# An attention and mixture-of-experts block on one core: near maxima in one instruction, a remainder kept in PSUM, and several heads' exponentials in one PSUM bank

## Chip, cores, metric

The kernel runs on one core of a Trainium2 chip. The metric is the device time of one execution in microseconds (us). A profiled execution also has a span, from its first to its last instruction.

## What is computed

The input x is 8 blocks of 1024 tokens of 256 features. It is layer-normalised once; attention (16 heads of 16, causal, rotary embedding, a learned bias by distance) and a mixture of 8 experts (top 2) both read the result, and the output is x plus their gated product. Cut to what the change touches:

```
q = q * cos + _rotate_half(q) * sin
k = k * cos + _rotate_half(k) * sin
bias = rel_emb[buckets].transpose(2, 0, 1)[None]
scores = jnp.einsum('bhqd,bhkd->bhqk', q, k) / sqrt(HD) + bias
scores = jnp.where(causal, scores, jnp.float32(-1000000000.0))
attn = jax.nn.softmax(scores, axis=-1)
ctx = jnp.einsum('bhqk,bhkd->bhqd', attn, v)
...
x = x + s * g
```

The bias depends on the distance of query and key alone, and from a distance of 113 on it is that of the last bucket; the kernel subtracts the last bucket's value everywhere, which a softmax doesn't see, so that the bias is zero from there on.

## The kernel before

Four stages follow one another. `phase_a` normalises, routes the tokens to queues, and writes the table of the bias by distance. `phase_b` runs the experts over 136 tiles of 128 queued tokens; meanwhile SyncE loads what attention needs, the bias tables among it, one table in each turn of its loop. `phase_c` is attention, with the gathering of the experts' results beside it. `phase_d` projects the context and writes the output.

Attention works by units of 4 heads of one block of 1024 tokens: 4 units a block, 32 in all. For each unit there are two passes over the scores.

- The **maximum pass** (`maxi`, one unit ahead) has the queries on the partitions. For query tile `qt` of 128 queries TensorE writes the scores of all keys up to it into a bank of a ring of 3 (`ring`). The last 512 keys are "near" items, one head or more to a bank, what is before them "far" items: 38 items a unit (`MAXI`). VectorE reduces: for a near item of more than 256 keys a `tensor_reduce` over all but the last 256 (line 1139) and, for each head, a `tensor_tensor_reduce` over the last 256, which adds the table `biasT` and takes the maximum (line 1144; it shows as CUSTOM_DVE_ANT_0 and a read of its accumulator); for a far item a `tensor_reduce` (line 1150). The partial maxima go to 3 columns of `mp`, and line 1155 reduces these to `mx`.
- `mT` turns `mx` over on TensorE (line 1032), and VectorE splits its negative into three bf16 parts, `mpart`: a first part (line 1162), the remainder `mr` in SBUF (1164), a second part cast from it (1167), and the rest (1169). SyncE copies the parts into rows 96 to 98 of the queries' stack `qst`, so that the next scores come out with the maximum subtracted.
- The **exponential pass** has the keys on the partitions. A "piece" is one head of a key tile `kt`, at most 512 queries: TensorE writes it into one of 3 banks (`st_ps`, line 1043), VectorE adds the table `bias` to the first 256 columns where the piece begins at the diagonal (`add_bias`, line 1174), ScalarE takes the exponential into `prob` (line 1239), and the bank is free for the third piece after. There are 48 pieces a unit, 32 of them with an addition. `pv` (line 1053) multiplies by the values, 4 heads at a time, once all pieces of the key tile have their exponentials. After the last one (`last`) ScalarE copies the sums (1249), TensorE turns them over (`back`, 1062) and VectorE divides (`norm`, 1182 and 1186).

Every engine runs its list of steps in order. The list of a unit is made by `plan` from `OWN` (the pieces, with the `pv` of key tile kt-1 among the pieces of kt) and from tables that say ahead of which own step an item stands: `MAX_AT` for the 38 items, `QKT_AT` and `PROJ_AT` for the transposes of the unit two ahead and the projections of the unit three ahead (`qkT`, `proj`, which share the ring), `MT_AT`, `P1_AT`, `GATE_AT`. In `take` TensorE waits until the item three before in the ring has been read. GpSimd rotates, splits and gathers beside this.

Of the kernel before, what the change touches and what calls it, by code (L numbers as in the profile page):

```python
# [464 lines left out]
def phase_b(nc, cst, ffn, att, frow_dram, xT_dram, xs, ys, tab):  # L465

    U = 4
    with ExitStack() as ctx:  # L468
# [215 lines left out]
def phase_c(nc, att, xT_dram, ctx_dram, slots_dram, dl_dram, unused, ys, gate_dram):  # L684
# [4 lines left out]
    with ExitStack() as ctx:  # L689
# [130 lines left out]
        for kt in range(T):  # L820
            for h in range(G):
                OWN += [("piece", q, p) for q, p in enumerate(PIECES) if p[:2] == (kt, h)]
                if kt and h in (1, 2):
                    OWN += [("pv", *p) for p in [p for p in PV if p[0] == kt - 1][h - 1:h]]
# [3 lines left out]
        MAX_AT = (0, 0, 0, 0, 0, 2, 3, 3, 5, 7, 9, 10, 11, 14, 14, 16, 19, 19, 21, 24, 24, 25, 27, 29,  # L828
                  31, 32, 34, 34, 37, 38, 39, 39, 44, 44, 46, 48, 50, 51)
# [149 lines left out]
        def _(pe):  # L979
            M = nc.tensor  # L980

            def take(u, r):
# [639 lines left out]
```

## Time and profile before

| | |
|---|---|
| median of 3 runs | 2161.28 us (2161.16 to 2164.49) |
| profiled execution: time | 2161.83 us |
| profiled execution: span | 2160.1 us |
| TensorE, VectorE, ScalarE, GpSimd busy | 1805.2, 1617.4, 1046.9, 920.6 us |
| first `phase_c` maxima to the end of the last unit | 682.1 to 2055 us |

Busy time is the union of an engine's instructions. A duration in the profile covers an instruction's way through its engine; where the next one starts before it ends, the difference of the starts says how long the engine was held. An idle time stands in square brackets behind the instruction that it precedes, with what ended it.

### The profile page before, as it was taken

Reading aid. Unit: us, or ns where it says so; the run is one execution under the profiler, and the core shown is the slowest. Engines: PE = TensorE matmul, PEld = TensorE weight load, DVE = VectorE, ACT = ScalarE, POOL = GpSimd, SP = SyncE. Lnnn points to the kernel's source line nnn. Section 1 sums busy time; section 2 is a strip of 40 time slices with the busy share of each in tenths; the row PEclk is TensorE's granted clock in tenths of the full one; section 3 lists DMA queues with packets and bytes.
Section 4 is the critical chain, followed back from the end, with each engine's and each line's share of the span. In section 5 each row is a group of like instructions: output and inputs, shape, how many; then the busy total and the mean of one; then the engine's idle time right before and its main releaser. Section 6 shows DMA issues by size and latency. Waiting matters only on the chain. (4 is left out here: it accounts for less than half of the span.)

```text
span 2160.1 us, 42810 instructions
## 1 busy us (share of the span) xinstructions
PE 1805.2 (84%) x10133; PEld 962.3 (45%) x10134; DVE 1617.4 (75%) x5510; ACT 1046.9 (48%) x2563; POOL 920.6 (43%) x985
## 2 busy tenths in 40 slices
PE   3441799999996889989888898899899899988767
PEld 3431466666654344444444444344444444442256
DVE  5664233333337999999999899999899999999545
ACT  1110233333322466656666665666566566656522
POOL 3776111111116445554554555455545545553200
PEclk7555899999996899999999999999999999999989
DMA  5774332332324244343433443353344344333099
GB/s 190 271 259 170 133 96 96 96 100 97 100 78 61 40 89 71 58 88 62 71 70 70 68 83 63 59 97 53 70 81 69 54 87 75 55 70 50 26 307 325
DMA packets 178707, 219.23 MB, mean 101 GB/s; under 512 B 60567, under 2 KB 136602, under 8 KB 176460
## 3 DMA queue, kind: packets, MB, share of 16 engines
q1 hardware_dynamic: 159308, 164.97, 35.4%
q0 software_dynamic: 19200, 51.93, 7.1%
q8 instruction: 85, 1.39, 0.3%
q14 instruction: 114, 0.93, 0.2%
HBM read 95.83 MB, written 76.69 MB: 80 GB/s over the span
## 5 line engine op out<-in xcount | busy, mean ns | idle before, releaser
L1239 ACT ACTIVATE c_prob<-c_ps 128x512 f32<-128x512 f32 (+3 forms) x1536 | 672.3, 497 | 468.0 <-DVE c_ps L1174 460.4
L1043 PE MATMUL c_ps<-c_qst,c_kst 99*128 99x512 bf16 (+3 forms) x1536 | 468.6, 344 | 66.0 <-ACT c_prob L1239 54.7
L1026 PE MATMUL c_ps<-c_kst,c_qst 96*128 96x512 bf16 (+3 forms) x1536 | 434.4, 350 | 33.4 <-issue 15.7
L1174 DVE TENSOR_TENSOR c_ps<-c_ps,att_bias 128x256 f32<-128x256 f32 (+1 forms) x1024 | 401.6, 417 | 57.2 <-PE c_ps L1043 51.8
L1144 DVE CUSTOM_DVE_ANT_0 c_ps<-c_ps,att_bias 128x256 f32<-128x256 f32 (+1 forms) x1024 | 405.6, 411 | 11.2 <-PE c_ps L1026 10.4
L1053 PE MATMUL c_ps<-c_prob,c_vst 128*32 128x512 f32 (+3 forms) x3072 | 333.3, 507 | 49.8 <-ACT c_prob L1239 46.6
L1043 PEld LDWEIGHTS c_ps<-c_qst,c_kst 99*128 99x128 bf16 x1536 | 145.6, 99 | 441.2 <-ACT c_prob L1239 295.6
L1139 DVE TENSOR_REDUCE c_mp<-c_ps 128x1 f32<-128x256 f32 (+1 forms) x768 | 300.6, 391 | 6.7 <-PE c_ps L1026 6.5
L658 DVE SCALAR_TENSOR_TENSOR b_ga<-b_th,b_ps 128x256 f32<-128x256 f32 x136 | 57.3, 421 | 279.5 <-ACT b_th L629 279.5
L574 PE MATMUL b_ps<-ffn_wgu,b_xT 128*128 x544 | 258.6, 598 | 0.9 <-ACT b_xT L622 0.4
L1150 DVE TENSOR_REDUCE c_mp<-c_ps 128x1 f32<-128x384 f32 (+3 forms) x352 | 214.5, 633 | 16.1 <-PE c_ps L1026 16.0
L549 POOL DMA_DIRECT2D tiles_y<-b_y x136 | 73.7, 542 | 353.3 <-DVE b_y L671 352.9
L1026 PEld LDWEIGHTS c_ps<-c_kst,c_qst 96*128 96x128 bf16 x1536 | 139.5, 101 | 183.5 <-DVE c_mp L1144 72.9
L1306 POOL TENSOR_TENSOR c_rest<-c_rest,c_part 128x512 f32<-128x512 f32 x64 | 74.0, 1157 | 292.8 <-ACT c_rest L1223 292.8
L1008 PE MATMUL c_ps<-att_wqkv,att_xT 128*128 128x192 f32 x1024 | 193.3, 334 | 5.5 <-PEq L468 5.4
L1008 PEld LDWEIGHTS c_ps<-att_wqkv,att_xT 128*128 128x128 f32 x1024 | 176.6, 195 | 23.8 <-issue 7.7
L236 POOL DMA_INDIRECT queue_x<-a_xn,a_slot x128 | 124.9, 976 | 82.2 <-issue 40.6
L1326 POOL DMA_INDIRECT c_y<-tiles_y,c_row_now x128 | 123.7, 967 | 59.3 <-issue 32.6
L629 ACT ACTIVATE b_th<-b_ps 128x256 f32<-128x256 f32 x136 | 52.2, 384 | 189.0 <-PE b_ps L574 189.0
L1144 DVE DVE_READ_ACCUMULATOR2_ANT c_mp<- 128x1 f32 x1024 | 140.7, 137 | 0.0
L592 PE MATMUL b_ps<-ffn_wd,b_hT 128*128 x544 | 139.9, 380 | 0.5 <-ACT b_hT L636 0.5
L1053 PEld LDWEIGHTS c_ps<-c_prob,c_vst 128*32 128x32 f32 x3072 | 61.3, 109 | 147.0 <-ACT c_prob L1239 99.3
(139 smaller groups left out, 2235.7 us busy)
## 6 DMA issues: line engine op xcount, KB each, us to landing
c_qst<-c_part SPq DMA_DIRECT2D x192, 128.0 KB, 5.1
c_kst<-c_part SPq DMA_DIRECT2D x192, 128.0 KB, 5.8
b_xt<-queue_x SPq DMA_DIRECT2D x136, 128.0 KB, 2.1
tiles_y<-b_y POOLq DMA_DIRECT2D x136, 128.0 KB, 2.2
a_xb<-in_x SPq DMA_DIRECT2D x8, 1024.0 KB, 6.5
xT<-a_xT SPq DMA_DIRECT2D x8, 1024.0 KB, 12.2
att_xT<-xT SPq DMA_DIRECT2D x8, 1024.0 KB, 7.2
gate<-c_z SPq DMA_DIRECT2D x32, 256.0 KB, 2.7
```

The source lines that it names most:

```text
L236: nc.gpsimd.indirect_dma_start(xs[:, :], bass.IndirectOffsetOnAxis(ap=slot[:, j, c * T + t:c * T + t + 1], axis=0), xn[:, j, t, :], None). ...
L574: ins = M.matmul(gu_ps[:, j % 2, :], xT[:, j % 2, k, :], wgu[:, bass.ds(e, 1), k, :].rearrange("p o n -> p (o n)"), start=(k == 0), stop=( ...
L592: ins = M.matmul(y_ps[:, j % 2, 0:D], hT[:, j % 2, k, :], wd[:, bass.ds(e, 1), k, :].rearrange("p o n -> p (o n)"), start=(k == 0), stop=( ...
L1008: ins = M.matmul(bank[:, t * 256:t * 256 + 3 * G * HD], xT[:, k, (2 * p + t) * P:(2 * p + t + 1) * P], wqkv[:, k, j % NG, :], start=(k == ...
L1026: ins = M.matmul(bank[:, c:c + keys], qst[0:KROWS, j % NG, h, qt * P:(qt + 1) * P], kst[0:KROWS, j % NG, h, k0:k0 + keys], start=True, sto ...
L1043: M.matmul(st_ps[q % NS][:, 0:e - c], kst[0:KROWS + MROWS, j, h, kt * P:(kt + 1) * P], qst[0:KROWS + MROWS, j, h, kt * P + c:kt * P + e], ...
L1053: ins = M.matmul(o_ps[32 * h:32 * h + 32, c0:c1], vst[:, g, kt, h, :], prob[:, (kt * G + h) % PS, c0 - kt * P:c1 - kt * P], start=(kt == 0 ...
L1139: V.tensor_reduce(out[:, :, 1], bank[:, :, 0:keys - wn], AX.X, ALU.max)
L1144: ins = V.tensor_tensor_reduce(out=bank[:, h, keys - wn:keys], in0=bank[:, h, keys - wn:keys], in1=biasT[:, (j % NG) * G + h0 + h, 2 * P - ...
L1150: ins = V.tensor_reduce(out[:, :, 2], bank, AX.X, ALU.max)
L1174: V.tensor_tensor(st_ps[q % NS][:, 0:w], st_ps[q % NS][:, 0:w], bias[:, j * G + h, 0:w], ALU.add).then_inc(biased, 1)
L1239: nc.scalar.activation(prob[:, (kt * G + h) % PS, c:e], st_ps[q % NS][:, 0:e - c], ACT.Exp).then_inc(exped, 1)
```

## The change

It has four parts. A near item of exactly 512 keys (query tiles 3 to 7) is one `tensor_tensor_reduce` a head over all 512, with a table in two parts: a row of zeros, set once by GpSimd, and the head's `biasT`. The remainder `mr` lies in the PSUM bank of the transposed maxima, in its second 128 columns, and TensorE takes that bank again when all three parts are written. The table for the additions is 240 columns wide, not 256, in a tensor of its own, and both tables of a head are loaded in one turn of the first 16 of SyncE's loop. And pieces are packed: heads whose piece has 256 or 128 columns share a bank, one addition and one exponential serving them (128-column heads at the diagonal two by two); the columns from 512 on of key tiles 2 and 3 come after the four heads' first 512, two and four heads to a bank. 48 pieces become 39, and the tables of places are written anew for the shorter list.

```diff
+DMAX = 113
+WB = P + DMAX - 1
...
-            assert NX // U - 2 == 2 * H
+            def tables(h):
+                sp.dma_start(att["bias"][:, bass.ds(h, 1), :].rearrange("p o r -> p (o r)"),
+                             skewed[bass.ds(2 * h, 1), :, 0:WB].rearrange("o p r -> (o p) r")
+                             ).then_inc(att["loaded"], 16)
+                sp.dma_start(att["biasT"][:, bass.ds(h + 1, 1), :].rearrange("p o r -> p (o r)"),
+                             skewed[bass.ds(2 * h + 1, 1), :, 0:2 * P].rearrange("o p r -> (o p) r")
+                             ).then_inc(att["loaded"], 16)
...
-            with sp.Fori(1, NX // U - 1) as i:
+            with sp.Fori(1, H + 1) as i:
                 for j in range(U):
                     body(i, j)
+                tables(i - 1)
...
+            nc.gpsimd.memset(att["biasT"][:, 0, :], 0.0).then_inc(far_zero, 1)
...
-        mp = sb("mp", [P, G * T, 3])
+        mp = sb("mp", [P, G * T, 2])
-        mr = sb("mr", [G * T, P])
...
+        def pieces_of(kt):
+            rest_ = S - kt * P
+            per = max(1, 256 // rest_ if rest_ < 256 else 512 // rest_)
+            out = []
+            for h in range(0, G, per):
+                out.append((kt, h, per, 0, min(rest_, 512)))
+                if rest_ - 512 > 256:
+                    out.append((kt, h, 1, 512, rest_))
+            if 0 < rest_ - 512 <= 256:
+                per = 512 // (rest_ - 512)
+                out += [(kt, h, per, 512, rest_) for h in range(0, G, per)]
+            return out
...
+            here = [("piece", q, p) for q, p in enumerate(PIECES) if p[0] == kt]
+            late = [("pv", *p) for p in PV if p[0] == kt - 1]
+            for n, st in enumerate(here):
+                OWN.append(st)
+                if n >= len(here) // 2 - 1:
+                    OWN += late[:1]
+                    late = late[1:]
...
-        QKT_AT = (10, 15)
-        PROJ_AT = (19, 29, 44, 50)
-        MT_AT = 55
+        QKT_AT = (10, 14)
+        PROJ_AT = (18, 26, 39, 44)
+        MT_AT = 47
...
-                    pe.wait_ge(mr_ready, (u + (1 + k)) + 1)
+                    pe.wait_ge(m_ready, (u + (1 + k)) * 3 + 3)
...
+                for h in range(h0, h0 + per):
+                    at = (h - h0) * (e - c)
+                    ins = M.matmul(st_ps[q % NS][:, at:at + e - c], kst[0:KROWS + MROWS, j, h, kt * P:(kt + 1) * P],
+                                   qst[0:KROWS + MROWS, j, h, kt * P + c:kt * P + e], start=True, stop=True)
+                ins.then_inc(st_full, 1)
...
-                    if keys > wn:
+                    if wn < keys < 4 * P:
                         V.tensor_reduce(out[:, :, 1], bank[:, :, 0:keys - wn], AX.X, ALU.max)
...
+                        if keys == 4 * P:
+                            scores = bank[:, h, :].rearrange("p (z k) -> p z k", z=2)
+                            table = biasT[:, 0:e + 1:e, :]
...
-                src = bank[0:G * T, 0:P]
+                src, mr = bank[0:G * T, 0:P], bank[0:G * T, P:2 * P]
...
+                w = min(WB, e)
+                near = st_ps[q % NS][:, 0:per * e].rearrange("p (h k) -> p h k", h=per)[:, :, 0:w]
+                V.tensor_tensor(near, near, bias[:, j * G + h:j * G + h + per, 0:w], ALU.add).then_inc(biased, 1)
...
+                nc.scalar.activation(prob[:, at:at + per, c:e],
+                                     st_ps[q % NS][:, 0:per * (e - c)].rearrange("p (h k) -> p h k", h=per),
                                      ACT.Exp).then_inc(exped, 1)
```

Three places show what the tables move. The first is VectorE at the end of a unit, from the last far maxima over mx to the additions of key tile 7. Before:

```order
L1174 TENSOR_TENSOR c_ps<-c_ps,att_bias 128x256
L1150 TENSOR_REDUCE c_mp<-c_ps 128x1
L1155 TENSOR_REDUCE c_mx<-c_mp 128x32
L1174 TENSOR_TENSOR c_ps<-c_ps,att_bias 128x256 x2
L1174 TENSOR_TENSOR c_ps<-c_ps,att_bias 128x128
L1162 TENSOR_SCALAR c_mpart<-c_ps 32x128
L1164 SCALAR_TENSOR_TENSOR c_mr<-c_ps,c_mpart 32x128
L1167 CAST c_mpart<-c_mr 32x128
L1169 TENSOR_TENSOR c_mpart<-c_mr,c_mpart 32x128
L1174 TENSOR_TENSOR c_ps<-c_ps,att_bias 128x128 x3
```

The change, at the same place:

```order
L1211 TENSOR_TENSOR c_ps<-c_ps,att_bias 128x2x240
L1186 TENSOR_REDUCE c_mp<-c_ps 128x1
L1191 TENSOR_REDUCE c_mx<-c_mp 128x32
L1211 TENSOR_TENSOR c_ps<-c_ps,att_bias 128x2x240
L1198 TENSOR_SCALAR c_mpart<-c_ps 32x128
L1200 SCALAR_TENSOR_TENSOR c_ps<-c_ps,c_mpart 32x128
L1203 CAST c_mpart<-c_ps 32x128
L1205 TENSOR_TENSOR c_mpart<-c_ps,c_mpart 32x128
L1211 TENSOR_TENSOR c_ps<-c_ps,att_bias 128x256 x2
```

Between mx and the split stands one addition, not three, and behind the split two, not three; the remainder is written to and read from PSUM.

The second is TensorE in the second key tile: pieces (line 1043), maxima (1026), the second transposes ahead (1016), and the first product's second half (1053). Before:

```order
L1026 MATMUL c_ps<-c_kst,c_qst 128x512 x2
L1043 MATMUL c_ps<-c_qst,c_kst 128x384
L1016 MATMUL c_ps<-att_ident,c_qkf 128x128 x4
L1053 MATMUL c_ps<-c_prob,c_vst 32x512 x4
L1026 MATMUL c_ps<-c_kst,c_qst 128x128 x4
```

The change:

```order
L1056 MATMUL c_ps<-c_kst,c_qst 128x512 x2
L1056 MATMUL c_ps<-c_kst,c_qst 128x128 x4
L1046 MATMUL c_ps<-att_ident,c_qkf 128x128 x4
L1085 MATMUL c_ps<-c_prob,c_vst 32x512 x4
L1075 MATMUL c_ps<-c_qst,c_kst 128x384
```

The four packed far maxima of tile 4 have moved ahead of the transposes, and a piece has moved behind the product.

The third is TensorE at the end of a unit, from the last projection to the product of key tile 6. Before:

```order
L1008 MATMUL c_ps<-att_wqkv,att_xT 128x192 x4
L1043 MATMUL c_ps<-c_qst,c_kst 128x256
L1026 MATMUL c_ps<-c_kst,c_qst 128x512
L1053 MATMUL c_ps<-c_prob,c_vst 32x384 x4
L1043 MATMUL c_ps<-c_qst,c_kst 128x256 x2
L1043 MATMUL c_ps<-c_qst,c_kst 128x128
L1032 MATMUL c_ps<-att_ident,c_mx 32x128
L1043 MATMUL c_ps<-c_qst,c_kst 128x128
L1053 MATMUL c_ps<-c_prob,c_vst 32x256 x4
```

The change:

```order
L1038 MATMUL c_ps<-att_wqkv,att_xT 128x192 x4
L1075 MATMUL c_ps<-c_qst,c_kst 128x256 x2
L1056 MATMUL c_ps<-c_kst,c_qst 128x512
L1085 MATMUL c_ps<-c_prob,c_vst 32x384 x4
L1075 MATMUL c_ps<-c_qst,c_kst 128x256 x2
L1062 MATMUL c_ps<-att_ident,c_mx 32x128
L1075 MATMUL c_ps<-c_qst,c_kst 128x128 x2
L1085 MATMUL c_ps<-c_prob,c_vst 32x256 x4
```

Two matmuls of 256 or 128 columns are now one piece, and each product stands behind one such piece of the next key tile.

## Rows read from the trace of the kernel before

**Rows 1.** The page: busy time of each engine, share of the span, instructions.

```profile
PE 1805.2 (84%) x10133; PEld 962.3 (45%) x10134; DVE 1617.4 (75%) x5510; ACT 1046.9 (48%) x2563; POOL 920.6 (43%) x985
```

**Rows 2.** One line's instructions: line 1155, the row maxima; duration ns min/median/max, first and last start.

```profile
L1155 DVE TENSOR_REDUCE c_mx<-c_mp x32: 252/253/254, 713.0 to 2011.6; 128x32 f32<-128x96 f32 x32
```

**Rows 3.** Windows: stretch, length, busy time by engine, granted TensorE clock, DMA share, GB/s.

```profile
270.00:560.00 290.00, 290.00 (x1151) 178.75 (x1151) 112.63 (x288) 97.88 (x288) 51.99 (x96) 1.00 0.30 97
1299.20:1307.30 8.10, 5.63 (x42) 3.21 (x40) 7.56 (x33) 2.57 (x7) 6.46 (x9) 0.79 0.23 66
1307.30:1340.80 33.50, 31.39 (x202) 14.41 (x201) 31.63 (x105) 24.29 (x57) 15.70 (x14) 1.00 0.42 65
1308.30:1318.00 9.70, 8.06 (x45) 2.87 (x45) 9.28 (x38) 8.51 (x18) 1.30 (x2) 1.00 0.18 46
1318.00:1341.00 23.00, 22.53 (x155) 11.19 (x155) 21.57 (x67) 15.78 (x40) 13.79 (x12) 1.00 0.51 71
1980.00:2011.60 31.60, 27.15 (x163) 7.52 (x160) 31.07 (x106) 19.77 (x43) 7.55 (x9) 1.00 0.09 24
2019.10:2052.60 33.50, 25.53 (x145) 6.11 (x143) 13.26 (x34) 21.14 (x49) 3.80 (x3) 0.88 0.06 17
```

**Rows 4.** Timeline of TensorE: start, duration, engine, line, instruction, count [idle before].

```profile
1333.86 0.60 PE L1026 MATMUL c_ps<-c_kst,c_qst 96*128 96x512 bf16 x2
1334.30 1.46 PE L1008 MATMUL c_ps<-att_wqkv,att_xT 128*128 128x192 f32 x8
1335.60 0.49 PE L1043 MATMUL c_ps<-c_qst,c_kst 99*128 99x384 bf16 x2
```

**Rows 5.** Timeline of VectorE: reductions, add-and-max and its accumulator, and the 512-column reduction.

```profile
1318.37 0.69 DVE L1150 TENSOR_REDUCE c_mp<-c_ps 128x4 f32<-128x512 f32 x1 [0.53 <-PE c_ps L1026]
...
1321.39 0.41 DVE L1139 TENSOR_REDUCE c_mp<-c_ps 128x1 f32<-128x256 f32 x1
1321.72 0.42 DVE L1144 CUSTOM_DVE_ANT_0 c_ps<-c_ps,att_bias 128x256 f32<-128x256 f32 x1
1322.06 0.14 DVE L1144 DVE_READ_ACCUMULATOR2_ANT c_mp<- 128x1 f32 x1
...
1339.21 0.68 DVE L1150 TENSOR_REDUCE c_mp<-c_ps 128x1 f32<-128x512 f32 x1
1339.80 0.42 DVE L1174 TENSOR_TENSOR c_ps<-c_ps,att_bias 128x256 f32<-128x256 f32 x1
```

**Rows 6.** Groups by line and shape: busy us, mean ns of one, idle before it.

```profile
L1239 ACT ACTIVATE c_prob<-c_ps 128x512 f32<-128x512 f32 x768 | 437.0, 603 | 328.5 <-DVE c_ps L1174 325.0
...
L1139 DVE TENSOR_REDUCE c_mp<-c_ps 128x1 f32<-128x256 f32 x640 | 264.9, 414 | 6.2 <-PE c_ps L1026 6.2
...
L1239 ACT ACTIVATE c_prob<-c_ps 128x128 f32<-128x128 f32 x256 | 65.8, 277 | 68.3 <-DVE c_ps L1174 68.3
```

**Rows 7.** Timeline of VectorE: the split of the maxima and the additions behind it.

```profile
1341.88 0.27 DVE L1162 TENSOR_SCALAR c_mpart<-c_ps 32x128 bf16<-32x128 f32 x1
...
1342.49 0.40 DVE L1167 CAST c_mpart<-c_mr 32x128 bf16<-32x128 f32 x1
1342.93 1.37 DVE L1169 TENSOR_TENSOR c_mpart<-c_mr,c_mpart 32x128 bf16<-32x128 f32 x1
1344.23 0.68 DVE L1174 TENSOR_TENSOR c_ps<-c_ps,att_bias 128x128 f32<-128x128 f32 x3
```

**Rows 8.** One line's instructions, for lines 1164, 1167 and 1169; columns as in rows 2.

```profile
L1164 DVE SCALAR_TENSOR_TENSOR c_mr<-c_ps,c_mpart x32: 278/278/279, 714.1 to 2012.9; 32x128 f32<-32x128 f32 x32
L1167 DVE CAST c_mpart<-c_mr x32: 214/408/1254, 714.4 to 2013.2; 32x128 bf16<-32x128 f32 x32
L1169 DVE TENSOR_TENSOR c_mpart<-c_mr,c_mpart x32: 278/1374/1376, 714.7 to 2014.5; 32x128 bf16<-32x128 f32 x32
```

**Rows 9.** Timelines of VectorE at norm, of TensorE at a unit's last product.

```profile
1307.32 0.36 DVE L1182 RECIPROCAL c_rs<-c_ps 128x32 f32<-128x32 f32 x1 [0.46 <-PE c_ps L1062]
...
1345.27 0.66 PE L1053 MATMUL c_ps<-c_prob,c_vst 128*32 128x128 f32 x8 [1.73 <-ACT c_prob L1239]
```

More of the change, by code:

```diff
@@ L534, in _ @@
             sp.dma_start(att["xT"][:], xT_dram[0]).then_inc(att["loaded"], 16)
-            with sp.Fori(1, NX // U - 1) as i:
+            with sp.Fori(1, H + 1) as i:
                 for j in range(U):
                     body(i, j)
-                sp.dma_start(att["bias"][:, bass.ds(i - 1, 1), :].rearrange("p o r -> p (o r)"),
-                             skewed[bass.ds(i - 1, 1), :, 0:2 * P].rearrange("o p r -> (o p) r")
-                             ).then_inc(att["loaded"], 16)
+                tables(i - 1)
+            with sp.Fori(H + 1, NX // U - 1) as i:
+                for j in range(U):
+                    body(i, j)
             for j in range(U):
@@ L805, in phase_c @@
         QKT = [("qkT", c) for c in range(2)]
-        PIECES = [(kt, h, c, min(S - kt * P, c + 512))
-                  for kt in range(T) for h in range(G) for c in range(0, S - kt * P, 512)]
+        def pieces_of(kt):
[10 more added lines that the diff above has]
+            return out
+        PIECES = [p for kt in range(T) for p in pieces_of(kt)]
         NP = len(PIECES)
@@ L820, in phase_c @@
         for kt in range(T):
[L821 to L829, printed above, removed]
-        QKT_AT = (10, 15)
-        PROJ_AT = (19, 29, 44, 50)
-        MT_AT = 55
-        P1_AT = 20
-        GATE_AT = 36
+            here = [("piece", q, p) for q, p in enumerate(PIECES) if p[0] == kt]
[5 more added lines that the diff above has]
+                    late = late[1:]
+        MAX_AT = (0, 0, 0, 0, 0, 2, 3, 3, 5, 7, 9, 10, 11, 14, 14, 14, 18, 18, 20, 21, 21, 23, 25, 26,
+                  28, 28, 30, 30, 32, 33, 34, 34, 39, 39, 40, 41, 44, 45)
+        QKT_AT = (10, 14)
+        PROJ_AT = (18, 26, 39, 44)
+        MT_AT = 47
+        P1_AT = 19
+        GATE_AT = 30
         END_AT = (2, 5, 7)
@@ L1032, in mT, with piece @@
                 M.transpose(bank[0:G * T, 0:P], mx[:], ident[:]).then_inc(ring_full, 1)
-            def piece(u, j, q, kt, h, c, e):
+            def piece(u, j, q, kt, h0, per, c, e):
                 if isinstance(u, int) and u == 0 and q == 0:
@@ L1142, in maxi @@
                     for h in range(per):
+                        e = 1 + (j % NG) * G + h0 + h
+                        if keys == 4 * P:
+                            scores = bank[:, h, :].rearrange("p (z k) -> p z k", z=2)
+                            table = biasT[:, 0:e + 1:e, :]
+                        else:
+                            scores, table = bank[:, h, keys - wn:keys], biasT[:, e, 2 * P - wn:2 * P]
                         ins = V.tensor_tensor_reduce(
-                            out=bank[:, h, keys - wn:keys], in0=bank[:, h, keys - wn:keys],
-                            in1=biasT[:, (j % NG) * G + h0 + h, 2 * P - wn:2 * P],
+                            out=scores, in0=scores, in1=table,
                             scale=1.0, scalar=LOWEST, op0=ALU.add, op1=ALU.max,
@@ L1149, in maxi @@
                 else:
-                    ins = V.tensor_reduce(out[:, :, 2], bank, AX.X, ALU.max)
+                    ins = V.tensor_reduce(out[:, :, 1], bank, AX.X, ALU.max)
                 ins.then_inc(max_done, 1)
@@ L1190, in body @@
                 for st in steps(u):
-                    if st[0] == "piece" and st[2][2] == 0:
-                        add_bias(u, j, st[1], *st[2][:2])
+                    if st[0] == "piece" and st[2][3] == 0:
+                        add_bias(u, j, st[1], *st[2])
                     elif st[0] == "norm":
@@ L1229, in second, with piece @@
                                rest[:, c * 512:(c + 1) * 512]).then_inc(p1_ready, 1)
-            def piece(u, q, kt, h, c, e):
+            def piece(u, q, kt, h, per, c, e):
                 if h == 0 and c == 0 and (later(u, 1) or kt >= 2):
```

29 lines of the change are left out of this document (14 added, 15 removed).

## The prediction

> **What bounds the kernel now.** I read the page's totals first: VectorE is busy 75% of the span and TensorE 84% [rows 1], a mean over four stages. Only the attention stage is touched in what it computes, so I looked for its period: the reduction to the row maxima (line 1155, "mx" below) starts 32 times from 713.0 to 2011.6 [rows 2], so a unit takes 1298.6/31 = 41.9 us and 31 periods are 60% of the span. Then I cut one unit by windows [rows 3]. From mx to the division by the row sums (line 1182, "norm") it takes 8.1 us; VectorE works 7.56 of them, TensorE 5.63. From norm to the next mx it takes 33.5 us; VectorE works 31.63, TensorE 31.39, ScalarE 24.29. Both look like the limit, and which one it is changes on the way: from 1308.3 to 1318.0 it is VectorE (9.28 of 9.70 us, ScalarE close behind with 8.51, TensorE 8.06); from 1318.0 to 1341.0 it is TensorE (22.53 of 23.00, VectorE 21.57).
>
> Two checks on that. In unit 30, where no later unit is left to project or to transpose for, the same VectorE work takes 31.6 us, and VectorE is busy 31.07 of them [rows 3]: taking work off TensorE alone gives 1.9 us. And a matmul row is longer than what it holds TensorE for: two 512-column matmuls are listed with 0.60 us, but what is behind them starts 0.44 us later, and the eight projection matmuls listed with 1.46 us start 1.30 us ahead of the next piece, with no wait named between [rows 4]. In this stretch TensorE is full by its starts too.
>
> A rule of the Trainium skill speaks the other way (Perfetto Trace Analysis, "Identifying the Most-Contended Engine"): matmul busy time says little about TensorE's headroom, which is to be judged by the busy share of weight loads. Here that is 11.19 of 23.00 us; by this rule TensorE has room, and the second rival below is the result. The spacing of the starts is why I don't follow it.
>
> **The parts of the change.** All times are from start to start on VectorE, which is what an instruction holds it for.
>
> 1. *Near maxima of 512 keys.* In query tiles 3 to 7 a head now costs a reduction of 256 columns (1321.39 to 1321.72, 0.33 us) and an add-and-max of 256 (1321.72 to 1322.06, 0.34) [rows 5]; it becomes one add-and-max of 512, its table half zeros. No row shows that one. A reduction of 512 holds VectorE for 0.59 (1339.21 to 1339.80) [rows 5], so a column costs (0.59-0.33)/256 = 1.02 ns and an instruction 0.07 us by itself. Bounds: 0.59, and 0.67, where the two-part table costs all that is saved. I take 0.61, near the first, since the work per column is the same; 20 heads x 0.06 = **1.2 us a unit** (bounds 1.6 and 0). The 640 reductions that go hold 264.9 us of busy time [rows 6]; nearly all of it comes back as columns. The Trainium skill (Perfetto Trace Analysis, "Optimizing Scalar/DVE Operations") puts the cost of a VectorE instruction on PSUM near 125 ns whatever its size; by that the 20 would give 2.5 us a unit. The 0.07 of the rows decides.
>
> 2. *The remainder of the split maxima in PSUM.* The cast (line 1167) and the subtraction (1169) run from 1342.49 to 1344.23, 1.74 us [rows 7]. All their operands lie in SBUF, and their durations go from 214 to 1254 ns and from 278 to 1376 ns [rows 8], while line 1164, with one operand in PSUM and one in SBUF, is 278 to 279 in all 32 units [rows 8]: something holds the first two that does not hold the third. With the remainder in PSUM both have the third's form. The two PSUM-reading instructions ahead of them take 1341.88 to 1342.49, 0.61 [rows 7]; so 1.74-0.61 = **1.13 us a unit** (bounds 1.3 and 0). In the first pass they were not held, and nothing is won.
>
> 3. *The additions of the near table.* 32 a unit become 28, and 28 x 256 + 4 x 128 = 7680 columns become 24 x 240 + 2 x 480 + 2 x 256 = 7232: 448 x 1.02 ns + 4 x 0.07 = **0.74 us**. The reduction at mx loses 32 elements: 0.03.
>
> 4. *Packing.* 48 exponentials become 39. One costs 603 ns at 512 columns and 277 at 128 [rows 6], so 0.17 by itself: ScalarE loses 9 x 0.17 = 1.5 us a unit, hidden where VectorE or TensorE sets the pace; and key tiles 0 and 1, where it is close to the limit, aren't packed. TensorE has the same 48 matmuls and columns. What moves is its order: the packed far maxima of tile 4 now stand ahead of the second transposes, whose bank is then that of the head before last (tile 4, head 2) and not of head 1, so TensorE waits for one more add-and-max, about 0.6 us; that eats part of what the first ten microseconds win. At a unit's end the products of key tiles 5 and 6 stand one piece behind the piece they need, not two. For tile 5 a projection (1.30 us) lies between; for tile 6 only the transpose of the maxima, and the stretch hangs on VectorE there anyway.
>
> 5. *Loads in the expert stage.* 32 table loads go out two in an iteration over the first half. TensorE is busy 290.00 of 290.00 us there, the DMA share is 0.30 [rows 3]: nothing, on either side; without that cover a later x tile would show as TensorE idle. The clearing on GpSimd is one instruction there: nothing.
>
> **The sum, by stretch.** VectorE sheds 1.2+1.13+0.74+0.03 = 3.1 us a unit.
> - mx to norm, VectorE's: 1.13 + 0.03, and of the additions 2 x 0.34 + 4 x 0.20 become 0.56 + 2 x 0.34, 0.24. Against it, the last exponential is 256 wide and not 128, 0.1 later, and the chain over it (product, copy, transposes back) ends this stretch: VectorE waits 0.46 for it already [rows 9]. **1.3**.
> - norm to mx: 1.2 + 24 x 16 x 1.02 ns (0.39) + 0.1 = 1.7 on VectorE. TensorE is idle 0.47 in its 23 us, and the first 9.7 can give 0.6 less part of the wait of point 4. **0.9** (bounds 0.3 and 1.7).
>
> 2.2 x 31 = 68.2. Units 29 and 30 have no projections and give the whole 1.7: 1.6 more. The first pass gives 20 x 0.06, 1.1. The last unit, 48 pieces and no maxima in 33.5 us [rows 3], is 0.70 a piece; nine fewer give from 9 x 0.17 = 1.5 to 9 x 0.70 = 6.3; I take 2, since what the pieces hold stays. Together 72.9. The profiled execution took 2161.83 (span 2160.1 and 1.7 around it), 0.5 above the median of 2161.28: **2089 us**.
>
> **Rivals.**
> - *VectorE alone sets the pace* (0.20). All 3.1 us count: 3.1 x 31 + 3.1 = 99, 2063 us. For it: VectorE is busy 31.63 of 33.5, and a quicker VectorE frees TensorE's banks sooner. Against: rows 4. If, besides, TensorE's clock no longer fell after its idle 1.73 us [rows 9] (granted 0.79 of full in the 8.1 us, so part of them at 1.2 GHz), the 0.46 at norm could go, 14 us more.
> - *The packed pieces cost TensorE* (0.13). A product that waits for the piece just ahead of it leaves TensorE idle in the end of the unit, and another spell at 1.2 GHz follows. One spell costs 8.1 x 0.21 = 1.7 us of its work; if it falls into the full 23 us it is lost: (2.2-1.7) x 31 + 5 = 20, 2141 us.
> - *The remainder is held all the same* (0.04), since two of its parts stay in SBUF: 1.13 x 31 = 35 less, 2124 us. Line 1164 speaks against it.
> - *Nothing measurable* (0.03): waits of several kinds eat all.
> - *Slower* (0.05): the add-and-max over 512 columns with a table in two parts loses its rate. The point from which that decides is 2.2/20 = 0.11 us more than my 0.61. At twice the time a column, 2.04 ns, it takes 1.11: 20 x 0.44 = 8.8 a unit lost, 1.9 won, 6.9 x 31 = 214, 2376 us. Against it: a reduction over 4 x 128 columns is listed with 0.69 us, over 512 in a row with 0.68 [rows 5].
>
> **The numbers.** The forecast, with 2073 to 2105 around it, has 0.55. From 2050 (all of VectorE's gain at the best price) to 2128 the range holds it, the first rival, the third and a third of the second: 0.83. Faster by over 0.2%, about what can be told from no change here, are forecast and first three rivals: 0.92; within it 0.03; slower 0.05.
>
> **What would show it.** The 512-column add-and-max listed near 0.69 us and followed 0.61 later; the cast and the subtraction near 0.28 in every unit; mx to norm near 6.8 us, norm to mx near 32.6; between, TensorE busy in all but some tenths of the last 23 us and VectorE idle more than now. I am wrong on TensorE if norm to mx falls under 32, wrong on the order if it stays at 33.5, wrong on point 1 if the new instruction takes over 0.75.

## The result, and the profile after

| | before | changed |
|---|---|---|
| median, us | 2162.89 (4 runs, 2161.16 to 2168.73) | 2146.46 (4 runs, 2143.86 to 2150.50) |
| ratio, 95% interval | | 0.9921 [0.9894, 0.9948] |
| profiled execution: time, span | 2161.83, 2160.1 | 2150.50, 2148.5 |

Faster by 0.8%, some 16 us where 73 were forecast; 2146 lies above the range. VectorE's instructions became about as cheap as forecast; the attention stage gave most of that back. The page's totals of the changed kernel, against [rows 1], then four of its lines in the form of [rows 2, 8]:

```profile
PE 1789.3 (83%) x10133; PEld 954.8 (44%) x10134; DVE 1540.9 (72%) x4742; ACT 1041.2 (48%) x2275; POOL 918.3 (43%) x986
```

```profile
L1191 DVE TENSOR_REDUCE c_mx<-c_mp x32: 219/220/222, 714.6 to 2001.1; 128x32 f32<-128x64 f32 x32
...
L1200 DVE SCALAR_TENSOR_TENSOR c_ps<-c_ps,c_mpart x32: 286/286/288, 715.7 to 2002.1; 32x128 f32<-32x128 f32 x32
...
L1203 DVE CAST c_mpart<-c_ps x32: 278/278/279, 716.0 to 2002.4; 32x128 bf16<-32x128 f32 x32
...
L1205 DVE TENSOR_TENSOR c_mpart<-c_ps,c_mpart x32: 278/278/280, 716.3 to 2002.7; 32x128 bf16<-32x128 f32 x32
```

VectorE is busy 76.5 us less, 2.5 us in each of 31 periods (3.1 were forecast, counted from start to start), yet the last mx (now line 1191) starts only 10.5 us earlier. The cast and the subtraction take 278 ns in all 32 units, where they took up to 1254 and 1376. And the add-and-max over 512 columns, in VectorE's timeline:

```profile
1304.86 0.73 DVE L1181 CUSTOM_DVE_ANT_1 c_ps<-c_ps,att_biasT 128x512 f32<-128x512 f32 x1
...
1305.51 0.45 DVE L1211 TENSOR_TENSOR c_ps<-c_ps,att_bias 128x240 f32<-128x240 f32 x1
1305.87 0.68 DVE L1181 CUSTOM_DVE_ANT_1 c_ps<-c_ps,att_biasT 128x512 f32<-128x512 f32 x1
...
1306.47 0.45 DVE L1211 TENSOR_TENSOR c_ps<-c_ps,att_bias 128x240 f32<-128x240 f32 x1
```

From start to start it holds VectorE for 0.65 and 0.60 us, an addition of 240 columns for 0.36. Where the time stayed is seen in the windows of two units of the changed kernel (columns as in [rows 3]): first one where mx to norm takes 6.93 us, with norm to mx cut in two below it, then one where it takes 6.33, with a part of its norm to mx below:

```profile
1295.14:1302.07 6.93, 5.34 (x41) 3.23 (x41) 6.36 (x30) 2.39 (x5) 5.41 (x9) 0.75 0.18 49
1302.07:1335.92 33.85, 31.59 (x202) 14.41 (x200) 30.45 (x84) 24.30 (x51) 16.75 (x15) 1.00 0.46 70
1302.07:1311.80 9.73, 7.61 (x39) 2.72 (x37) 9.29 (x30) 7.51 (x15) 2.79 (x3) 1.00 0.30 78
1311.80:1335.92 24.12, 23.98 (x163) 11.69 (x163) 21.16 (x55) 16.79 (x36) 13.96 (x12) 1.00 0.52 67
...
1840.94:1847.27 6.33, 4.32 (x42) 2.51 (x43) 6.19 (x31) 2.38 (x5) 5.11 (x8) 1.00 0.19 54
1847.27:1883.88 36.61, 33.97 (x201) 15.05 (x198) 30.83 (x87) 24.45 (x51) 17.05 (x16) 0.91 0.41 64
1851.60:1858.30 6.70, 6.42 (x21) 2.20 (x22) 4.30 (x13) 4.62 (x10) 1.16 (x1) 0.50 0.01 4
```

Two things are to be seen. In the first unit TensorE's clock falls ahead of norm (0.75 granted), as before, and norm to mx is 33.85 us, 0.3 longer than before, not 0.9 shorter. In the second unit the clock is full ahead of norm, and falls 4.3 us behind it: for 6.7 us it is granted 0.50, that is 1.2 GHz, with TensorE busy 6.42 of them, and norm to mx takes 36.61. The first unit's 0.3 begins in its first ten microseconds. TensorE there, and VectorE a little later:

```profile
1310.44 0.82 PE L1056 MATMUL c_ps<-c_kst,c_qst 96*128 96x512 bf16 x6
1311.89 0.65 PE L1046 MATMUL c_ps<-att_ident,c_qkf 128*128 128x128 f32 x4 [0.63 <-DVE c_mp L1181]
1312.48 1.06 PE L1085 MATMUL c_ps<-c_prob,c_vst 128*32 128x512 f32 x8
```

```profile
1312.27 0.69 DVE L1186 TENSOR_REDUCE c_mp<-c_ps 128x4 f32<-128x512 f32 x1
1314.06 0.41 DVE L1211 TENSOR_TENSOR c_ps<-c_ps,att_bias 128x240 f32<-128x240 f32 x1 [1.11 <-PE c_ps L1075]
```

The second transposes wait 0.63 us for their bank; the product behind them starts 10.41 us after norm; VectorE then idles 1.11 for a piece that stands behind that product. In the kernel before, this product started 9.61 after norm (norm at 1307.32 [rows 9]):

```profile
1316.93 1.06 PE L1053 MATMUL c_ps<-c_prob,c_vst 128*32 128x512 f32 x8
```

The starts of mx and norm, unit by unit, give this for all kernels measured (norm to mx over units 1 to 28, mx to norm over 1 to 30; the last column counts units 1 to 28 with a stretch of lowered clock that begins behind norm, read in windows of 0.25 us):

| kernel | mx to norm: median, sum | norm to mx: median, sum | clock falls behind norm |
|---|---|---|---|
| before | 8.14, 254.2 | 33.62, 941.2 | 0 |
| changed | 6.94, 221.2 | 33.92, 961.9 | 8 |
| vector_only | 6.30, 212.5 | 34.52, 958.6 | 17 |
| far4_back | 6.33, 215.0 | 34.62, 960.4 | 21 |
| remainder_only | 6.43, 215.8 | 33.68, 963.2 | 13 |
| pack_only | 8.05, 251.7 | 34.27, 960.0 | 1 |
| near_only | 8.14, 253.8 | 33.52, 938.1 | 0 |
| far4_sbuf | 7.92, 249.6 | 33.31, 934.6 | 1 |
| warm_before | 7.55, 255.0 | 33.62, 945.3 | 4 |
| warm | 6.33, 215.1 | 33.30, 933.0 | 0 |
| after_warm | 6.33, 216.0 | 33.91, 953.3 | 3 |
| warm48 | 6.30, 215.2 | 33.36, 935.4 | 1 |
| warm_c | 6.64, 218.3 | 33.33, 940.3 | 2 |
| proj_late | 6.89, 225.6 | 32.64, 917.7 | 3 |

### The profile page after: what moved, and what is told of

It is laid out like the page before. It is cut to its first block and busy times, and to the rows that moved or that the text cites. A ratio compares the mean times of both kernels' runs of the same rounds, so it can differ in the third digit from the quotient of the medians.

```text
span 2148.5 us, 41934 instructions
## 1 busy us (share of the span) xinstructions
PE 1789.3 (83%) x10133; PEld 954.8 (44%) x10134; DVE 1540.9 (72%) x4742; ACT 1041.2 (48%) x2275; POOL 918.3 (43%) x986
## 5 line engine op out<-in xcount | busy, mean ns | idle before, releaser
L1276 ACT ACTIVATE c_prob<-c_ps 128x512 f32<-128x512 f32 (+2 forms) x1248 | 646.1, 566 | 366.5 <-DVE c_ps L1211 342.2
L1075 PE MATMUL c_ps<-c_qst,c_kst 99*128 99x512 bf16 (+3 forms) x1536 | 445.1, 343 | 51.9 <-ACT c_prob L1276 40.6
L1211 DVE TENSOR_TENSOR c_ps<-c_ps,att_bias 128x240 f32<-128x240 f32 (+2 forms) x896 | 380.5, 438 | 115.2 <-PE c_ps L1075 104.2
L1056 PE MATMUL c_ps<-c_kst,c_qst 96*128 96x512 bf16 (+3 forms) x1536 | 429.4, 349 | 29.4 <-issue 16.0
L1181 DVE CUSTOM_DVE_ANT_1 c_ps<-c_ps,att_biasT 128x512 f32<-128x512 f32 x600 | 408.7, 707 | 18.7 <-PE c_ps L1056 15.9
L1075 PEld LDWEIGHTS c_ps<-c_qst,c_kst 99*128 99x128 bf16 x1536 | 136.4, 99 | 414.4 <-ACT c_prob L1276 219.1
L1181 DVE CUSTOM_DVE_ANT_0 c_ps<-c_ps,att_biasT 128x256 f32<-128x256 f32 (+2 forms) x424 | 164.3, 429 | 21.7 <-PE c_ps L1056 13.2
```

What stands on the lines that cost most here:

```text
L1056: ins = M.matmul(bank[:, c:c + keys], qst[0:KROWS, j % NG, h, qt * P:(qt + 1) * P], kst[0:KROWS, j % NG, h, k0:k0 + keys], start=True, sto ...
L1075: ins = M.matmul(st_ps[q % NS][:, at:at + e - c], kst[0:KROWS + MROWS, j, h, kt * P:(kt + 1) * P], qst[0:KROWS + MROWS, j, h, kt * P + c:k ...
L1181: ins = V.tensor_tensor_reduce(out=scores, in0=scores, in1=table, scale=1.0, scalar=LOWEST, op0=ALU.add, op1=ALU.max, accum_out=out[:, h, ...
L1211: V.tensor_tensor(near, near, bias[:, j * G + h:j * G + h + per, 0:w], ALU.add).then_inc(biased, 1)
L1276: nc.scalar.activation(prob[:, at:at + per, c:e], st_ps[q % NS][:, 0:per * (e - c)].rearrange("p (h k) -> p h k", h=per), ACT.Exp).then_in ...
```

## The experiments

All times are medians, with the ratio to the kernel before on the same chip. They were made to tell apart three accounts of the missing 57 us: the clock, the new order of TensorE, and a TensorE that was full anyway.

**vector_only**: the three VectorE changes with the 48 pieces and the tables of places of before. Against the changed kernel:

```diff
-            rest_ = S - kt * P
...
+            return [(kt, h, 1, c, min(S - kt * P, c + 512)) for h in range(G) for c in range(0, S - kt * P, 512)]
...
-        MAX_AT = (0, 0, 0, 0, 0, 2, 3, 3, 5, 7, 9, 10, 11, 14, 14, 14, 18, 18, 20, 21, 21, 23, 25, 26,
+        MAX_AT = (0, 0, 0, 0, 0, 2, 3, 3, 5, 7, 9, 10, 11, 14, 14, 16, 19, 19, 21, 24, 24, 25, 27, 29,
...
-        PROJ_AT = (18, 26, 39, 44)
+        PROJ_AT = (19, 29, 44, 50)
```

> The three VectorE changes with the order and the 48 pieces of before. Theory (the new order of the first ten microseconds costs what the VectorE changes win): the stretch from mx to norm shortens to 6.3 to 7.0 us as in the changed kernel (8.1 before), and from norm to mx it does not lengthen: 32.9 to 33.3 us (33.5 before, 33.9 in the changed kernel). About 1.2 + 0.4 us a unit, 2161 - 50 = 2105 to 2120. Rival (the clock, which now falls behind norm in some units, costs it whatever the order): norm to mx 35 us and more in a third of the units here too, 2130 to 2145. Rival (packing is not at fault at all): as the changed kernel, 2146.

2136.13 us, 0.9873 [0.9852, 0.9895]: better than the whole change, far from what VectorE shed, and within the range of the rival on the clock. Norm to mx is 33.3 to 33.4 in units whose clock stays up, and 34.5 to 36.0 in most others.

**far4_back**: the changed kernel with the packed far maxima of tile 4 behind the second transposes and the product again.

```diff
-        MAX_AT = (0, 0, 0, 0, 0, 2, 3, 3, 5, 7, 9, 10, 11, 14, 14, 14, 18, 18, 20, 21, 21, 23, 25, 26,
+        MAX_AT = (0, 0, 0, 0, 0, 2, 3, 3, 5, 7, 9, 10, 11, 14, 14, 16, 18, 18, 20, 21, 21, 23, 25, 26,
```

> The changed kernel, with the packed far maxima of tile 4 behind the second transposes and the product again, as before. Theory (order): TensorE's wait of 0.63 us ahead of the second transposes and VectorE's idle 1.11 us behind the far maxima go; the product's second half starts 9.5 us behind norm, not 10.4, and norm to mx takes 33.0 to 33.2 us: 0.8 a unit, 2146 - 24 = 2120 to 2125. Rival (clock): norm to mx keeps its 35 to 36 us in the units where the clock falls there, and the gain is under 10 us: 2137 to 2146.

2139.91 us, 0.9889 [0.9873, 0.9906]: 6.5 below the changed kernel's median, as the rival had it. Its windows show why: mx to norm, norm to mx, and a part of the latter in one unit:

```profile
1288.08:1294.40 6.32, 4.31 (x42) 2.51 (x43) 6.18 (x29) 2.38 (x5) 5.10 (x8) 1.00 0.19 56
1294.40:1328.98 34.58, 32.63 (x201) 14.88 (x198) 30.80 (x86) 24.35 (x51) 17.07 (x16) 0.95 0.43 68
1298.95:1302.45 3.50, 3.46 (x11) 1.83 (x12) 2.82 (x8) 2.66 (x6) 0.00 (x0) 0.53 0.00 0
```

In 21 units of 28 the clock falls behind norm here. But for unit 1 (33.7), those have 34.5 to 34.9 from norm to mx; the others have 33.2 to 33.4: **the stretch of 3.5 us costs 1.3 us**. So the order's loss is gone, but more units have the slow stretch behind norm: norm to mx sums to the same as in the changed kernel, and the gain is the 6.2 us that mx to norm sheds.

**pack_only**: packing and the new order, with the old maxima, remainder and tables (against the changed kernel).

```diff
-DMAX = 113
+DMAX = 129
...
-                    if wn < keys < 4 * P:
+                    if keys > wn:
...
-                src, mr = bank[0:G * T, 0:P], bank[0:G * T, P:2 * P]
+                src = bank[0:G * T, 0:P]
```

> The packed pieces and their order, with the maxima, the remainder and the 256-column tables of before. Theory (order): mx to norm 8.0 us; norm to mx 34.2 to 34.6 (33.5 before), since the wait ahead of the second transposes is for a reduction more and VectorE has the old work: 2161 + 20 to 35 = 2181 to 2196. Rival (packing saves ScalarE and is neutral): 2155 to 2165.

2179.53 us, 1.0073 [1.0056, 1.0090], 1.5 us under the range of the theory: the packing with its order loses 16 us. Norm to mx is 34.27 against 33.62, and the clock falls ahead of norm as before, so this loss is not the clock's; after_warm and warm48 below lay it to the order. TensorE's wait at the second transposes is there too, 0.67 us.

**remainder_only**: the kernel before with the remainder in PSUM alone.

```diff
-                src = bank[0:G * T, 0:P]
+                src, mr = bank[0:G * T, 0:P], bank[0:G * T, P:2 * P]
...
-                    pe.wait_ge(mr_ready, (u + (1 + k)) + 1)
+                    pe.wait_ge(m_ready, (u + (1 + k)) * 3 + 3)
```

> The kernel before, with the remainder of the split maxima in PSUM alone. Theory: the cast and the subtraction take 0.28 us in every unit and mx to norm shortens by 1.1 us to 7.0; norm to mx stays at 33.5 where the clock falls ahead of norm. 2161 - 34 = 2125 to 2130. Rival (clock): where mx to norm is short enough for the clock to stay up, it falls behind norm instead and 1 to 2 us are given back there: 2135 to 2150.

2151.07 us, 0.9944 [0.9927, 0.9960], 1 us over the range of the rival on the clock and 21 over the theory's. Its profiled execution is the fastest of four (2143.47; the others took 2150.73 to 2151.97), and the sums here are that one's. Mx to norm loses 38 us over the 30 units, as this edit should give; norm to mx, which it doesn't touch, becomes 22 us longer, with 11 units at 34.7 to 36.3. This is the clock's exchange with nothing else changed.

**near_only**: the kernel before with the 512-key near maxima in one instruction (against vector_only).

```diff
-DMAX = 113
+DMAX = 129
...
-                src, mr = bank[0:G * T, 0:P], bank[0:G * T, P:2 * P]
+                src = bank[0:G * T, 0:P]
...
-                    pe.wait_ge(m_ready, (u + (1 + k)) * 3 + 3)
+                    pe.wait_ge(mr_ready, (u + (1 + k)) + 1)
```

> The kernel before with the near maxima of 512 keys in one instruction and nothing else: table of the additions 256 wide, remainder in SBUF, 48 pieces in the old order. Theory 1 (norm to mx is TensorE's nearly throughout; it is 33.3 us in vector_only where the clock doesn't fall, 0.2 less than before, though VectorE has 1.7 less to do there): norm to mx 33.3 to 33.4, 0.1 to 0.3 a unit, 2153 to 2161 us. Rival (the prediction's 1.2 us a unit count at least by half): 2143 us or less.

2160.10 us, 0.9978 [0.9967, 0.9988]: 4.9 us in all, and 0.1 us a unit from norm to mx. VectorE's 1.2 us a unit are won by the instruction and not by the kernel.

**far4_sbuf**: far4_back with the remainder in SBUF again.

```diff
-                src, mr = bank[0:G * T, 0:P], bank[0:G * T, P:2 * P]
+                src = bank[0:G * T, 0:P]
...
-                    pe.wait_ge(m_ready, (u + (1 + k)) * 3 + 3)
+                    pe.wait_ge(mr_ready, (u + (1 + k)) + 1)
```

> far4_back with one thing undone: the remainder in SBUF again, held for some 1.2 us a unit. Theory 1: VectorE's chain from mx to norm is 1.2 us longer, the stretch at 1.2 GHz is over before norm, norm to mx 33.2 to 33.4 in nearly all units and mx to norm 7.7 to 8.0; the sum of both is 41.0 to 41.3 against 40.9 in the units of far4_back with the stretch behind norm: 2139 to 2155 us. Theory 2 (what is taken from VectorE there counts in full): 1.2 x 31 = 37 more, 2177 us.

2148.26 us, 0.9917 [0.9901, 0.9934]. VectorE's chain ahead of norm is 1.6 us longer again (7.92 against 6.33) and the kernel only 6 us slower by the ratios, not 37: the clock is low ahead of norm, and norm to mx is 33.3 in nearly all units, also where the low clock reaches some 2 us past norm (0.97 granted in the second window). Its windows:

```profile
1294.83:1302.91 8.08, 5.48 (x40) 3.27 (x41) 7.44 (x31) 2.33 (x5) 6.25 (x10) 0.71 0.23 70
1302.91:1336.17 33.26, 32.55 (x202) 14.59 (x200) 30.43 (x85) 24.21 (x51) 15.96 (x14) 0.97 0.42 65
```

**warm**: far4_back, with matmuls written again where TensorE waits: the same product into the same place, so that the result stays as it is. In the tables of the edit stands how often an item or a piece is written. These are its waits in far4_back, in the unit of the windows above, two ahead of a product, one ahead of maxima and one ahead of the fourth piece:

```profile
1289.55 0.64 PE L1085 MATMUL c_ps<-c_prob,c_vst 128*32 128x256 f32 x8 [0.73 <-ACT c_prob L1276]
...
1291.35 0.42 PE L1085 MATMUL c_ps<-c_prob,c_vst 128*32 128x128 f32 x8 [0.50 <-ACT c_prob L1276]
...
1292.75 0.34 PE L1056 MATMUL c_ps<-c_kst,c_qst 96*128 96x384 bf16 x1 [0.43 <-DVE c_mp L1181]
...
1296.49 0.88 PE L1075 MATMUL c_ps<-c_qst,c_kst 99*128 99x512 bf16 x2 [1.29 <-ACT c_prob L1276]
```

```diff
+        AGAIN = {1: 3, 2: 2, 7: 6}
+        PAGAIN = {37: 7}
...
-                for h in range(h0, h0 + per):
+                for h in [*range(h0, h0 + per)] * AGAIN.get(MAXI.index(it), 1):
...
-                for h in range(h0, h0 + per):
+                for h in [*range(h0, h0 + per)] * PAGAIN.get(q, 1):
```

> The kernel far4_back with matmuls written again, the same data to the same place, in the idle times of TensorE around the unit's end: the last piece but one of a unit (128 columns, two heads) six times more, the maxima of tile 1 twice and once more, the first head of tile 3 five times more; some 2.5 us more work for TensorE in a unit, each bit of it ahead of a wait that it has anyway. Theory 1 (the loss is the stretch at 1.2 GHz that lies behind norm in 20 units of far4_back, where norm to mx is 34.6 and not 33.3 us): the granted clock stays at 1.0 behind norm, norm to mx is 33.2 to 33.5 in all units, mx to norm 6.3 to 6.5; 20 x 1.3 = 26 us less than far4_back, 2110 to 2118 us. Theory 2 (the clock only shows that TensorE waits, and what counts is TensorE's work): the same stretches, or the added work itself costs, 2140 us or more.

2117.03 us, 0.9780 [0.9760, 0.9800]: 23 us less than far4_back with more work. Norm to mx sums to 933 us where it was 960. The windows of the same unit: mx to norm, its first 6.27 us behind norm, the rest, and all of norm to mx:

```profile
1284.40:1290.73 6.33, 5.57 (x61) 3.77 (x61) 6.18 (x29) 2.39 (x5) 5.11 (x8) 1.00 0.18 54
1290.73:1297.00 6.27, 5.40 (x25) 2.16 (x23) 6.24 (x22) 4.46 (x9) 1.93 (x3) 1.00 0.47 118
1297.00:1323.94 26.94, 26.88 (x184) 12.52 (x181) 24.20 (x66) 19.73 (x43) 15.11 (x13) 1.00 0.46 60
1290.73:1323.94 33.21, 32.28 (x206) 14.67 (x203) 30.43 (x87) 24.20 (x51) 17.04 (x16) 1.00 0.46 71
```

**warm_before**: the same done to the kernel before, for its own waits.

```diff
+        AGAIN = {1: 7, 7: 4}
...
-                for h in range(h0, h0 + per):
+                for h in [*range(h0, h0 + per)] * AGAIN.get(MAXI.index(it), 1):
```

> The kernel before with matmuls written again in the same way: the maxima of tile 1 six times more in the 1.73 us that TensorE waits at the unit's end, the first head of tile 3 three times more behind norm. Theory 1: the stretch at 1.2 GHz lies ahead of norm there and is covered by VectorE's 7.56 of 8.1 us, so that it costs at most the 0.46 us by which norm waits: norm to mx stays at 33.5, mx to norm is 7.6 to 8.1; 2148 to 2163 us. Theory 2 (TensorE's clock costs the same wherever it falls): 1.3 us a unit less, 2120 to 2125 us.

2173.30 us, 1.0035 [1.0024, 1.0047]: slower, which neither theory expected. In the usual unit the first one holds (7.55 and 33.61, the clock at 1.00, below), some 0.6 us gained. But the five units in which the loop over blocks turns take 12.6 to 13.2 us from mx to norm, not 10.1 to 10.6, the first mx starts 7.4 us later, and four units fall back to 1.2 GHz behind norm. The added work costs where no wait covers it: at a turn TensorE idles 3.0 us ahead of the maxima that are written again, and only then are there 18 matmuls in 3.59 us, where the kernel before has six in 1.03; in the first pass it takes 33.9 us from the first maxima to mx and not 30.9. The rest of the 7.4 us lies ahead of attention and has no cause shown. The windows of a usual unit:

```profile
1348.45:1356.00 7.55, 6.03 (x57) 3.68 (x55) 7.45 (x32) 2.57 (x7) 6.03 (x9) 1.00 0.18 54
1356.00:1389.61 33.61, 31.63 (x203) 14.54 (x202) 31.64 (x107) 24.30 (x57) 16.17 (x15) 1.00 0.46 68
```

**after_warm**: the changed kernel, its order kept, with the edit of warm. Against warm:

```diff
-        MAX_AT = (0, 0, 0, 0, 0, 2, 3, 3, 5, 7, 9, 10, 11, 14, 14, 16, 18, 18, 20, 21, 21, 23, 25, 26,
+        MAX_AT = (0, 0, 0, 0, 0, 2, 3, 3, 5, 7, 9, 10, 11, 14, 14, 14, 18, 18, 20, 21, 21, 23, 25, 26,
```

> The changed kernel with the same matmuls written again as in warm. What differs from warm is the place of the packed far maxima of tile 4 alone. Theory (the order costs 0.6 us a unit by itself, 33.9 against 33.3 from norm to mx in the units where the clock does not fall behind norm): norm to mx 33.8 to 34.0 in nearly all units, 28 x 0.6 = 17 us more than warm, 2127 to 2136 us. Rival (the order matters only through the clock): as warm, 2114 to 2121 us.

2138.20 us, 0.9879 [0.9859, 0.9898], 2 us over the range given. Norm to mx is 33.7 to 33.9 with the clock up, 0.6 above warm: the order costs that by itself. The wait at the transposes stands unchanged in TensorE's timeline:

```profile
1309.56 0.65 PE L1049 MATMUL c_ps<-att_ident,c_qkf 128*128 128x128 f32 x4 [0.63 <-DVE c_mp L1184]
```

**warm48**: vector_only with the maxima written again.

```diff
+        AGAIN = {1: 3, 2: 2, 7: 6}
+        PAGAIN = {}
```

> vector_only (48 pieces, the old order) with the maxima of tile 1 and the first head of tile 3 written again as in warm. Theory (packing changes nothing that sets the time, since TensorE has the same columns and ScalarE is not the limit): norm to mx 33.3 to 33.5 in nearly all units, mx to norm 6.3; 2114 to 2124 us, the same as warm within what a measurement can tell. Rival (39 pieces are worth their 9 x 0.17 us of a unit, hidden so far by the clock): 2135 us or more.

2120.12 us, 0.9800 [0.9777, 0.9823], the same as warm within the intervals. With the clock up, 48 pieces and 39 are worth the same, as far as can be told.

**warm_c**: far4_back with the wait behind norm alone filled.

```diff
+        AGAIN = {7: 6}
+        PAGAIN = {}
```

> far4_back with only the first head of tile 3 written five times more, in the 1.29 us that TensorE waits behind norm. If that wait by itself is what the clock falls after: 2112 to 2120 us, norm to mx 33.2 to 33.4. If the waits of 0.73, 0.50 and 0.43 us ahead of norm are needed for it: the stretch at 1.2 GHz stays behind norm in most units, 2133 to 2142 us.

2129.78 us, 0.9843 [0.9821, 0.9864], between the two expectations. In the profiled execution, the fastest of four (2123.60), only 2 units have the low clock behind norm, but 11 have it ahead of norm, where warm has 5. Which of the waits it takes isn't settled by this.

**proj_late**: warm with a projection moved into the wait ahead of the product of key tile 6, for the piece written again there.

```diff
-        PROJ_AT = (18, 26, 39, 44)
+        PROJ_AT = (18, 26, 39, 48)
...
-        PAGAIN = {37: 7}
+        PAGAIN = {}
```

> warm with the last projection of a unit (eight matmuls, 1.30 us of TensorE) moved from the third-last key tile to behind the first piece of the last one, ahead of the product of key tile 6, in place of the piece written again there. Theory (from norm to mx TensorE is full but for the first 6.3 us, and VectorE has some 3 us to spare): norm to mx 32.0 to 32.2; mx to norm 0.5 to 0.8 longer, since an addition of VectorE stands behind it; 0.5 to 0.8 us a unit less, 2094 to 2106 us. Rival (VectorE sets the pace from norm to mx): norm to mx stays above 33 and mx to norm grows, 2117 us or more.

2109.81 us, 0.9753 [0.9726, 0.9780], the lowest median, though its interval and that of warm overlap; 4 us over the range given. Mx to norm grew by 0.56, as expected; norm to mx fell by 0.66 and not by 1.1 to 1.3. In its windows (mx to norm, first part of norm to mx, rest, all of norm to mx) the first 6.27 us are unchanged and the rest is 26.26 us, against 26.94 in warm:

```profile
1278.16:1285.04 6.88, 6.21 (x57) 4.33 (x57) 6.18 (x29) 2.81 (x7) 3.63 (x4) 1.00 0.13 42
1285.04:1291.31 6.27, 5.40 (x25) 2.15 (x23) 6.24 (x22) 4.46 (x9) 4.38 (x7) 1.00 0.43 108
1291.31:1317.57 26.26, 25.61 (x176) 11.19 (x173) 24.10 (x65) 19.18 (x41) 14.15 (x12) 1.00 0.50 66
1285.04:1317.57 32.53, 31.02 (x198) 13.35 (x195) 30.33 (x86) 23.64 (x49) 18.54 (x19) 1.00 0.49 74
```

So TensorE held that stretch (it has 0.06 us idle in warm), but once 0.7 us were taken from it, waits between the engines showed: it is now idle 0.65. Which of these waits comes first was not tried.

## Why the prediction was wrong, step by step

**Point 1** (near maxima) was right as a price: 0.60 to 0.65 us against 0.61. The rival that the two-part table halves the rate fell with it.

**Point 2** (the remainder): the four instructions of the split go from 2.35 us to 1.16 (starts at 1295.91 and 1297.07), 1.19 won against 1.13. The rival that it is held all the same fell too.

```profile
1295.91 0.28 DVE L1198 TENSOR_SCALAR c_mpart<-c_ps 32x128 bf16<-32x128 f32 x1
...
1297.07 0.88 DVE L1211 TENSOR_TENSOR c_ps<-c_ps,att_bias 128x256 f32<-128x256 f32 x2
```

**Mx to norm**, 1.3 a unit: 33 us less over 30 units, against 39. The size is near, but it is made of two kinds of unit that the sum did not tell apart. Where the clock is low ahead of norm, 1.2 us are won, about as forecast. Where it isn't, 1.8 are, as the wait of 0.46 at norm goes too, which the first rival had named for that case; and norm to mx pays.

**Norm to mx**, 0.9 a unit, is the step that failed: it lost 20.7 us over units 1 to 28 where 25 were to be won. Three things stand in this gap.
- *TensorE was full, and more so than "0.47 idle".* At a full clock and in the better order the stretch falls from 33.62 to 33.30, 0.3 a unit, 9 us: the lower bound of the prediction. near_only shows it from the other side: 1.2 us a unit off VectorE make 0.1. Only in the first 6.3 us is VectorE the limit (6.24 busy), and most of the near maxima stand behind that. In unit 30, without the projections and the transposes, far4_back needs 30.4 us, and there VectorE's saving does count: the changed kernel's unit 30 went from 31.7 to 30.1, 1.6 where 1.7 were forecast. (The window of 31.6 in [rows 3] starts just behind its norm.)
- *The order, point 4.* The wait at the second transposes was named with its size, 0.6 (measured 0.63), and then set against a gain of the first ten microseconds that hardly existed. The loss is 33.91 against 33.30, 0.6 x 28 = 17 us; pack_only puts 16 us on packing with its order.
- *The clock.* The remaining 12.7 us are units in which it falls behind norm (961.9 less 28 x 33.9). The prediction read that TensorE's granted clock was low in the 8.1 us ahead of norm, and its rivals laid that to the idle 1.73 us, but its sum let the slow stretch stay where it was. It follows waits, as filling them showed. Before, a low stretch began ahead of norm in every unit and in all but one was over at most 2.9 us behind it. There VectorE sets the pace, and it cost little more than the wait of 0.46 us at norm [rows 9]. With VectorE's chain 1.8 us shorter, TensorE's longest wait of a usual unit is no longer the 1.73 us ahead of norm [rows 9] but one behind it (1.29 in the unit of far4_back that is shown), and the stretch begins up to 5 us behind norm. What of it lies past the first 6.3 us falls where TensorE has nothing to spare.

Sum for units 1 to 28: 17 + 12.7 - 9 = 20.7. With 33 won ahead of norm, 0.2 in units 29 and 30 together (1.4 lost in 29, which has a slow stretch behind norm too, and 1.6 won in 30), and 1.6 and 0.4 lost before the first mx and in unit 0, that gives 10.5 us to the last mx, and 1.1 behind it (forecast 2): 11.6 us of span. The first pass gave nothing of its 1.1: 30.9 us from the first maxima to mx in both kernels.

The rival with a time nearest to the result, 2141, was the one of another spell at 1.2 GHz. Its price was near (1.7 us, measured 1.3 for 3.5 us of it), its cause was not: in far4_back each unit has one stretch, as before; it moved. It, too, was laid to the packing; vector_only and remainder_only have it without. Packing itself gained and cost nothing that can be told (warm48 against warm).

A rule of the Trainium skill that the prediction set aside can be judged now (Perfetto Trace Analysis, "Identifying the Most-Contended Engine": TensorE's headroom is read from the share of peak or the weight loads' busy share, not from matmul busy time). Here the weight loads are busy 12.52 of 26.94 us in warm, which by that rule is room; moving 1.30 us of matmuls out of the stretch shortened it by 0.7, so there was little. The rival that the rule leads to is the first in the prediction's list, VectorE alone, and not the second, as the prediction has it. For the clock, the Trainium skill's page TensorE: Matmul & The Clock Gate ("HAM oscillation — how this bites in real kernels") describes a matmul loop whose waits for transfers throw TensorE back to half clock in every turn. The traces show such a return in every unit of far4_back, where in the unit shown it follows waits for other engines, none of them over 1.29 us.

## What to carry to other kernels

Ask of every chain that is shortened what lies under it on another engine: a slow stretch of TensorE that costs nothing there may come out on the other side, so read the granted clock on both sides of the boundary, unit by unit. Price a saving in the stretch where it stands, and not by the unit; a unit that lacks part of the other engine's work shows which engine held it. Idle TensorE time next to a full stretch can be filled with work taken from that stretch (proj_late), or with repeated matmuls (warm); repeated matmuls pay only where a wait covers them and the stretch behind is TensorE's (warm_before).

## What the runs showed of the hardware

- In the units shown, the granted clock fell to 1.2 GHz for 3.5 us in far4_back, behind waits of TensorE no longer than 1.29 us each, and for 6.7 us in the changed kernel. With these waits filled by 23 repeated matmuls a unit it stayed at 1.00 in units 1 to 28 of warm but for the five in which the loop turns, and the kernel took 23 us less than far4_back.
- A cast and a subtraction over 32 x 128 elements took 278 ns in each of 32 units with one operand in PSUM; with all operands in SBUF they had taken 408 and 1374 at the median [rows 8]. Moving the remainder alone did it: 278 and 278 in remainder_only, and 332 and 1377 at the median in far4_sbuf. What held them in SBUF isn't shown.
- An add-and-max over 512 columns keeps its rate with a table in two parts: 0.60 to 0.65 us from start to start, against 0.59 for a plain reduction [rows 5].
